# Graph attention and graph convolution over 8 batches: row norms through x (W G), and adjacency masks on GpSimd

**Trace summary.** The page is one execution under the profiler, slowest core; times in us unless marked ns, Lnnn a source line. Parts: engine busy times, 40 slices in busy tenths (PEclk is TensorE's granted clock), DMA queues, the critical chain, the costliest instruction groups (busy, mean ns, idle before and its releaser), DMA issues.

```text
span 447.2 us, 13669 instructions
## 1 busy us (share of the span) xinstructions
PE 412.2 (92%) x5632; PEld 326.5 (73%) x5632; DVE 381.0 (85%) x857; ACT 254.4 (57%) x416; POOL 105.3 (24%) x161
## 2 busy tenths in 40 slices
PE   8698799999999999899998999999998999887992
PEld 8597698867977598676987679775987758474841
DVE  1579898988899988998899988999789979998833
ACT  2286556565547656486655656466664854457242
POOL 0201010320112610333112700135103421026162
PEclk9799999999999999999999999999999999999998
DMA  6969349998797679997899959998699557992311
GB/s 184 240 192 258 106 139 256 235 238 209 205 248 215 190 221 252 234 230 198 201 242 229 248 163 256 244 224 196 182 251 229 188 168 193 246 223 63 95 47 47
DMA packets 90749, 89.24 MB, mean 200 GB/s; under 512 B 8256, under 2 KB 82496, under 8 KB 90688
## 3 DMA queue, kind: packets, MB, share of 16 engines
q1 hardware_dynamic: 89712, 87.92, 79.8%
q10 hardware_dynamic: 976, 0.46, 0.5%
HBM read 84.15 MB, written 4.19 MB: 198 GB/s over the span
## 4 chain that ended last, share of the span: by engine, by line
PE 66%; DVE 24%; issue 5%; ACT 4%; POOL 1%; DVEq 0%; POOLq 0%
PE h_ps L394 19%; PE bank_u L408 16%; DVE masked L786 5%; DVE p_t L796 5%; DVE adj_t L807 4%; PE s_ps L364 4%; PE s_ps L370 3%; PE s_ps L371 3%; PE s_ps L374 3%; PE bank_e L318 3%; ACT score L571 3%; PE bank_e L408 2%; DVE xp_t L819 2%; PE bank_e L345 2%; PE bank_e L309 1%
## 5 line engine op out<-in xcount | busy, mean ns | idle before, releaser
L575 ACT ACTIVATE masked<-masked,neg_max 128x1024 f32<-128x1024 f32 x64 | 73.6, 1149 | 72.0 <-DVE neg_max L786 72.0
L786 DVE CUSTOM_DVE_ANT_0 masked<-score,masked 128x1024 f32<-128x1024 f32 x64 | 78.2, 1222 | 29.0 <-ACT score L571 28.4
L408 PE MATMUL bank_u<-adj_t,x 128*128 128x512 f32 x224 | 99.9, 593 | 0.4 <-DVE z L870 0.4
L394 PE MATMUL h_ps<-x_rep,p_t 32*128 32x129 f32 x3072 | 98.2, 274 | 1.8 <-issue 1.8
L394 PEld LDWEIGHTS h_ps<-x_rep,p_t 32*128 32x128 f32 x3072 | 90.7, 187 | 11.2 <-issue 10.5
L571 ACT ACTIVATE score<-s_ps 128x1024 f32<-128x1024 f32 x64 | 65.4, 1022 | 56.2 <-PE s_ps L374 41.4
L807 DVE STREAM_TRANSPOSE adj_t<-adj_quad 128x1024 f32<-128x1024 f32 x64 | 78.3, 1231 | 0.2
L796 DVE STREAM_TRANSPOSE p_t<-masked 128x1024 f32<-128x1024 f32 x64 | 77.7, 1214 | 0.7
L408 PEld LDWEIGHTS bank_u<-adj_t,x 128*128 128x128 f32 x224 | 40.9, 190 | 44.1 <-issue 43.0
L714 POOL TENSOR_SCALAR var_eps<-mv 128x4 f32<-128x4 f32 x32 | 10.0, 311 | 200.4 <-DVE mv L837 200.1
L708 POOL TENSOR_TENSOR rmag<-magsq,neg_half 128x4 f32<-128x4 f32 x16 | 19.6, 1255 | 127.8 <-DVE magsq L819 127.8
(11 more groups left out here) (98 smaller groups left out, 534.3 us busy)
## 6 DMA issues: line engine op xcount, KB each, us to landing
adj_nat<-in_adj_dram SPq DMA_DIRECT2D x64, 512.0 KB, 6.3
adj_quad<-in_adj_dram SPq DMA_DIRECT2D x256, 128.0 KB, 4.0
x_rep<-in_x_dram SPq DMA_DIRECT2D x96, 128.0 KB, 4.6
x_nat<-in_x_dram SPq DMA_DIRECT2D x30, 128.0 KB, 3.7
out_dram<-z SPq DMA_DIRECT2D x56, 64.0 KB, 2.0
out_dram<-x1b SPq DMA_DIRECT2D x6, 64.0 KB, 1.8
x_nat<-in_x_dram ACTq DMA_DIRECT2D x2, 128.0 KB, 3.4
b_sb<-in_L_gnn_bias_dram SPq DMA_DIRECT2D x2, 64.0 KB, 5.5
```

Of the source, the lines that this page charges most:

```text
L394: mm = pe.matmul(h_ps[:, a, 0:F + 1], p_t[group, half, (a + s) % Q * T + t, :], rows_x, start=(c == 0), stop=(c == C - 1))
L408: mm = pe.matmul(dst[:], x1[:, m, :], adj_t[:, (j * 2 + half) % RING, m, :], start=(m == 0), stop=(m == T - 1))
L575: nc.scalar.activation(masked[:, i % 2], masked[:, i % 2], ACT.Exp, scale=-1.0, bias=neg_max[:, j % 2, i:i + 1]).then_inc(exp_ready, 1)
L786: nc.vector.tensor_tensor_reduce(masked[:, i % 2], score[:, kept(i)], masked[:, i % 2], -1.0, TOP, ALU.add, ALU.min, neg_max[:, j % 2, i:i ...
```

**Old kernel.**

| what | value |
|---|---|
| median of three runs | 456.27 us (453.18 to 456.6) |
| the profiled execution's own time | 449.02 us |
| its span | 447.2 us |
| TensorE (PE) busy | 412.2 us, 92% |
| VectorE (DVE) busy | 381.0 us, 85% |
| ScalarE (ACT) busy | 254.4 us, 57% |
| GpSimd (POOL) busy | 105.3 us, 24% |
| mean transfer rate | 200 GB/s |
| chain that ended last, by engine | PE 66%, DVE 24%, issue 5%, ACT 4%, POOL 1% |

**Task.**

```python
# layer 0
Xp = einsum('bnf,fo->bno', x, W_a)
A = einsum('bno,bmo->bnm', Xp, Xp)
mag = norm(A, axis=2, keepdims=True)
A = A / (mag * swapaxes(mag, 1, 2))
e = where(A >= 0, A, -0.2 * A)
att = softmax(where(adj > 0, e, -9e15), axis=2)
h = elu(einsum('bnm,bmf->bnf', att, x) + bias0)
x1 = layernorm(x + h)
# layer 1
out = layernorm(x1 + einsum('bnm,bmo->bno', adj, x1 @ weight) + bias1)
```

**Change tried.** W_a is transposed once. In each batch TensorE forms W G from it and G, and the product whose rows are multiplied with x W is x^T's blocks times W G, in place of (x W)^T's blocks times G; the eight transposes of x W a batch, and their copies out of PSUM, are gone. The mask is made by GpSimd in the adjacency buffer itself, after the maximum of the row before, and VectorE joins scores and mask from there; the buffer's next load waits for that. In turn 4 the squares of the second half stand before the statistics, in batch 0 and in the last turn the adjacency transposes stand later, and near the end one projection stands before the attention.

```diff
-            def prep_xpT(j, g):
-                dst, full = open_bank(("xpT", j, g))
-                taken(("xp", j, g))
-                for t in range(HT):
-                    mm = pe.transpose(dst[:, t * P:(t + 1) * P], xp[:, g * HT + t, :], ident[:])
-                mm.then_inc(full, 1)
+            def prep_wT():
+                dst, full = open_bank(("wT", 0, 0))
+                pe.transpose(dst[:, 0:P], wa_sb[:], ident[:]).then_inc(full, 1)
+
+            def prep_wg(j):
+                dst, full = open_bank(("wg", j, 0))
+
+                taken(("wT", 0, 0))
+                taken(("gram", j, 0))
+                pe.matmul(dst[:, 0:F], w_t[:], gram[:], start=True, stop=True).then_inc(full, 1)
 
             def prep_y(j, g):
                 dst, full = open_bank(("y", j, g))
 
-                taken(("gram", j, 0))
-                taken(("xpT", j, g))
+                taken(("wg", j, 0))
                 for t in range(HT):
-                    mm = pe.matmul(dst[:, t * F:(t + 1) * F], xp_t[:, g * HT + t, :], gram[:], start=True, stop=True)
+                    mm = pe.matmul(dst[:, t * F:(t + 1) * F], xp_t[:, g * HT + t, :], wg[:], start=True, stop=True)
                 mm.then_inc(full, 1)
...
                     if i == 2:
+                        if nxt:
+                            prep_wg(j + 1)
                         attend(j - 1, 1, 18, C)
-                        if nxt:
-                            prep_xpT(j + 1, 0)
-                            prep_xpT(j + 1, 1)
...
+            project(B - 2, 0)
             attend(B - 1, 1, 0, C)
-            for half in range(2):
-                project(B - 2, half)
+            project(B - 2, 1)
...
                     leaky(j, i)
+                    if i == 2 and nxt:
+                        take(("wg", j + 1, 0), wg[:])
...
-                    if i == 2 and nxt:
-                        take_xpT(j + 1, 0)
...
+            def row_mask(k):
+
+                pool.wait_ge(nat_in[k % NAT], (k // NAT + 1) * 16)
+                if k > 1:
+                    pool.wait_ge(negv_ready, k)
+                nc.gpsimd.tensor_scalar(adj_nat[:, k % NAT], adj_nat[:, k % NAT], 0.0, MASKED, ALU.is_le, ALU.mult
+                                        ).then_inc(mask_ready, 1)
...
             for j in range(B):
                 last, old, nxt = j > 1, j > 0, j + 1 < B
                 for i in range(T):
+                    if 2 <= j * T + i + 1 < B * T:
+                        row_mask(j * T + i + 1)
                     if i == 0 and old:
                         inverse_std(0, j - 1, 0)
...
-            def row_mask(j, i):
+            def mask_and_max(j, i):
                 k = j * T + i
-                dve.wait_ge(nat_in[k % NAT], (k // NAT + 1) * 16)
+                dve.wait_ge(leaky_ready, k + 1)
+
+                dve.wait_ge(mask_ready, k + 1)
                 if k >= 2:
 
                     dve.wait_ge(pt_ready, k - 1)
-                nc.vector.tensor_scalar(masked[:, i % 2], adj_nat[:, k % NAT], 0.0, MASKED, ALU.is_le, ALU.mult
-                                        ).then_inc(mask_ready, 1)
-
-            def mask_and_max(j, i):
-                dve.wait_ge(leaky_ready, j * T + i + 1)
-                dve.wait_ge(mask_ready, j * T + i + 1)
-                nc.vector.tensor_tensor_reduce(masked[:, i % 2], score[:, kept(i)], masked[:, i % 2],
+                nc.vector.tensor_tensor_reduce(masked[:, i % 2], score[:, kept(i)], adj_nat[:, k % NAT],
                                                -1.0, TOP, ALU.add, ALU.min, neg_max[:, j % 2, i:i + 1]
                                                ).then_inc(negv_ready, 1)
...
-                        sp.wait_ge(mask_ready, k + 1)
+                        sp.wait_ge(negv_ready, k + 1)
                         load_nat(k + NAT)
...
                     if i == 4:
+                        if nxt:
+                            norm_squares(j + 1, 1)
                         statistics(h, 0, j - 1, 1)
-                        if nxt:
-                            norm_squares(j + 1, 1)
```

More of the change, by code:

```diff
@@ L54, in gnn_kernel @@
     uses = {b: [] for b in ("e", "u", "h0", "h1", "h2", "h3", "s0", "s1")}
-    for b, item in (("e", ("xT", 0, 0)), ("u", ("xT", 0, 1)), ("h0", ("xp", 0, 0)), ("h1", ("xp", 0, 1)), ("h2", ("gram", 0, 0)),
-                    ("e", ("xpT", 0, 0)), ("u", ("xpT", 0, 1)), ("h0", ("y", 0, 0)), ("h1", ("y", 0, 1)),
+    for b, item in (("e", ("xT", 0, 0)), ("u", ("xT", 0, 1)), ("h0", ("xp", 0, 0)), ("h1", ("xp", 0, 1)), ("h3", ("wT", 0, 0)),
+                    ("h2", ("gram", 0, 0)), ("e", ("wg", 0, 0)), ("h0", ("y", 0, 0)), ("h1", ("y", 0, 1)),
                     ("h2", ("xsT", 0, 0)), ("h3", ("xsT", 0, 1))):
@@ L62, in gnn_kernel @@
         if k == 1:
-            uses["e"].extend((("xT", k, 0), ("xp", k, 0), ("gram", k, 0), ("xpT", k, 0), ("y", k, 0), ("xsT", k, 0)))
-            uses["u"].extend((("xT", k, 1), ("xp", k, 1), ("xpT", k, 1), ("y", k, 1), ("xsT", k, 1)))
+            uses["e"].extend((("xT", k, 0), ("xp", k, 0), ("gram", k, 0), ("wg", k, 0), ("y", k, 0), ("xsT", k, 0)))
+            uses["u"].extend((("xT", k, 1), ("xp", k, 1), ("y", k, 1), ("xsT", k, 1)))
             continue
         if k < B:
-            uses["e"].extend((("xT", k, 0), ("xp", k, 0), ("gram", k, 0), ("xpT", k, 0), ("y", k, 0), ("y", k, 1)))
+            uses["e"].extend((("xT", k, 0), ("xp", k, 0), ("gram", k, 0), ("wg", k, 0), ("y", k, 0), ("y", k, 1)))
             uses["u"].extend((("xT", k, 1), ("xp", k, 1)))
@@ L73, in gnn_kernel @@
         if k < B:
-            uses["u"].append(("xpT", k, 1))
             uses["e"].extend((("xsT", k, 0), ("xsT", k, 1)))
@@ L120, in gnn_kernel @@
         gram = sb("gram", [P, F])
+        w_t = sb("w_t", [F, F])
+        wg = sb("wg", [P, F])
         xs_hi = sb("xs_hi", [P, 2, N], F32R)
@@ L436, in _ @@
             pe.wait_ge(wa_in, 16)
+            prep_wT()
             for g in range(2):
                 prep_xp(0, g)
-            prep_xpT(0, 0)
             prep_gram(0)
-            prep_xpT(0, 1)
+            prep_wg(0)
             for g in range(2):
@@ L457, in _ @@
                 if i == 3:
-                    prep_xpT(1, 0)
-                    prep_xpT(1, 1)
+                    prep_wg(1)
                 if i == 4:
@@ L538, in take @@
                 src = bank[b]
-                if item[0] == "gram":
+                if item[0] in ("gram", "wT", "wg"):
                     src = src[:, 0:F]
@@ L549, in take_xp @@
                 take(("xp", j, g), xp[:, g * HT:(g + 1) * HT, :])
-            def take_xpT(j, g):
-                take(("xpT", j, g), xp_t[:, g * HT:(g + 1) * HT, :])
             def scale_xp(j, g):
@@ L605, in _ @@
             take_xT(0, 0)
+            take(("wT", 0, 0), w_t[:])
             take_xp(0, 0)
-            take_xpT(0, 0)
             take(("gram", 0, 0), gram[:])
+            take(("wg", 0, 0), wg[:])
             scale_xp(0, 0)
@@ L628, in _ @@
                 if i == 3:
-                    take_xpT(1, 0)
-                    take_xpT(1, 1)
+                    take(("wg", 1, 0), wg[:])
                 if i in (5, 6):
@@ L644, in _ @@
                         take(("gram", j + 1, 0), gram[:])
-                    if i == 3 and nxt:
-                        take_xpT(j + 1, 1)
                     if i in (6, 7) and nxt:
@@ L734, in add_bias1 @@
                                         ).then_inc(x1b_ready, 1)
+            def row_mask(k):
[4 more added lines that the diff above has]
+                                        ).then_inc(mask_ready, 1)
+            row_mask(0)
             for g in range(2):
                 inverse_norm(0, g)
+            row_mask(1)
             for j in range(B):
@@ L884, in _ @@
             take(("xp", 0, 1), xp[:, HT:T, :])
-            take(("xpT", 0, 1), xp_t[:, HT:T, :])
             for g in range(2):
                 norm_squares(0, g)
-            row_mask(0, 0)
             dve.wait_ge(rmag_ready, 2)
@@ L897, in _ @@
             for i in range(T):
-                if i == 0:
-                    row_mask(0, 1)
                 mask_and_max(0, i)
@@ L904, in _ @@
                     transpose_p(0, i - 1)
-                    row_mask((i + 1) // T, (i + 1) % T)
                 if i in (4, 5):
                     norm_squares(1, i - 4)
-                for m in turns[i]:
-                    transpose_adj(m)
             split_xsT(1, 1)
@@ L912, in _ @@
             finish_attention(0, 0)
+            for m in turns[T - 1]:
+                transpose_adj(m)
             for j in range(1, B):
@@ L916, in _ @@
                 for i in range(T):
[L917 to L920, removed]
                     mask_and_max(j, i)
@@ L933, in _ @@
                     if i == 4:
-                        statistics(h, 0, j - 1, 1)
                         if nxt:
                             norm_squares(j + 1, 1)
+                        statistics(h, 0, j - 1, 1)
```

(7 more changed lines are left out.)

**After the run.** New time over old: 1.0514, so slower.

The change made the kernel slower: 474.20 us median (473.33 to 476.25, 4 runs) against 454.73 us (452.02 to 456.6, 4 runs) before, a ratio of 1.0514 with a 95% interval of [1.0455, 1.0573]. The time lies 31 us above the predicted 443 us and beyond the top of the range, 452 us.

The account below looks back on a forecast made before the run. TensorE was taken to bound the middle batches, busy 50.14 of 52.00 us. TensorE's savings -6, VectorE's relief -8 and GpSimd's mask +1 summed to -13 us, so 443 us, 434 to 452 us with 8 chances in 10.

Parts of the forecast that it names:

- the price of the mask: GpSimd's mask was taken at 1.5 to 2.5 us, from its 128x1024 addition at 2492 ns, the nearest row.
- loop of mask and maximum: At most 4.0 us a row: well under the middle's 6.5 us, over batch 0's 3.3 us.
- counted +1 us: Added cost of GpSimd's mask: its loop in batch 0, loads one row later, and powers between masks; +1 us.
- The powers between the masks: GpSimd's powers stand between its masks; named within the +1 us, with no size of their own.
- term of 8 us from VectorE's relief: VectorE loses 5.5 us of masks a batch; 1.3 us of TensorE's 1.86 us waits go, in six batches, 8 us.
- term for TensorE: Eight transposes a batch go, one multiplication for W G comes back: 0.74 us a batch, 6 us in eight.
- strongest way to the other side: GpSimd's comparison costs 5 us, the loop 6.5 us, over 7 us a row with powers and bias additions; kernel 470 us.

**Why the prediction was wrong.**

**Main cause: GpSimd makes a 128x1024 mask in 3.67 us on average, where VectorE took 0.69 us, and the mask stands in series with the row maximum on VectorE.** With the masks back on VectorE and everything else of the change kept, the kernel took 448.1 us instead of 474.2 us: the move costs 26 us, and the rest of the change gains about 6 us on the kernel before, measured beside it at 453.8 us. With GpSimd's mask cut to half its columns, 1.96 us, the kernel took 453.9 us, with the same list and the same hand-overs between engines.

**The step that failed** was the price of the mask. The prediction took 1.5 to 2.5 us, from GpSimd's 128x1024 addition at 2.49 us, "with two inputs where the mask has one". One input was not cheaper: two operations, a comparison and a multiplication, on one input took 3.67 us beside 2.35 us for one addition of two. An input count is no price, and the table of rows had no operation of that kind on GpSimd to read it from. The loop of mask and maximum was named rightly, but it came out at 5.15 us a turn (a turn is one block of 128 rows) and not at 4.0 us at most. Batch 0, where the first turns had taken 3.3 us, went from 34.6 to 46.5 us against a counted +1 us. That term was too small even by the prediction's own bound, which sets a loop of 4.0 us against turns of 3.3 us: 0.7 us a turn, 5.6 us over eight such turns. With only batch 0's masks on VectorE the kernel took 459.3 us, 14.9 us less than with all on GpSimd.

**The powers between the masks**, which GpSimd takes to turn squares into norms, were named and not summed. In two turns of batch 0 the mask stands behind a power that waits for squares which VectorE makes only after the previous maximum, and those turns take 8.1 us in place of 4.0 and 4.3 us. They lose 7.9 us, more than the 5.5 us of the three turns that only the loop lengthens. Letting masks start without waiting for the maximum gave 464.1 us, and left these two turns at 8.1 us: the order of GpSimd's list holds them, not the wait.

**What the loop should not have hurt, the middle batches, grew too**, by 8.2 us over six in the two traces, though the loop of 5 us is below the 6.5 us of a turn. Two things are seen there. First, GpSimd makes a mask, then the bias addition, and VectorE's next maximum falls on the addition. The timeline of the changed kernel from 163.9 us:

```profile
164.00 2.36 POOL L731 TENSOR_TENSOR x1b<-x,b_sb 128x1024 f32<-128x1024 f32 x1
...
164.17 3.27 DVE L792 CUSTOM_DVE_ANT_0 masked<-score,adj_nat 128x1024 f32<-128x1024 f32 x1 [1.12 <-ACT score L571]
```

The maximum takes 3.27 us in place of 1.22 us, and seven of the 64 took 1.69 to 3.27 us. Before, the addition had ended (147.58 + 2.38 us) by the time the maximum began at 151.00 us. Second, in the attention of these six batches TensorE stood still for 7.7 us in all while waiting for no engine, and not at all in those six before the change. That is nearly the whole 8.2 us, but it is a sum over one trace of each kernel. How the 8.2 us divide between the two, GpSimd's longer list and the scatter between executions was not isolated. With only batch 0's masks on VectorE the kernel still took 11.2 us more than with all of them there, so the other 56 masks do cost time. The Trainium skill, in "SBUF — State Buffer", section "SBUF: two separate sides", says that VectorE and GpSimd share one pair of ports, which an instruction of VectorE with two SBUF inputs needs as well. By that rule the trace agrees for the addition: the maximum ends 1.08 us after the addition does (167.44 and 166.36 us).

**The term of 8 us from VectorE's relief was wrong in its own right.** The prediction held that most of TensorE's waits of 1.86 us a batch, all for VectorE, would go with VectorE's load and the earlier squares. The wait for the squares did go, from 5.0 us in the whole kernel to none, with the masks on VectorE as well; the one for transposed weights fell from 9.0 to 6.0 us only with the masks left out. Yet other waits took their place. With the masks left out altogether, so that VectorE is relieved and GpSimd free, the kernel took 450.1 us, no less than the 448.1 us with the masks on VectorE. TensorE then waited 12.1 us in the attention for no engine, against 1.8 us before the change and 5.6 us with the masks on VectorE. With the loaded row blocks halved as well, this wait was 0.0 us, a middle batch 50.3 us, and the kernel took 434.6 us; TensorE's idle time in a middle batch was then 0.9 us, 1.0 us less than before the change, not far from the 1.3 us counted. So the step that failed here was that nothing else would hold TensorE once VectorE did not. The transfers, which the prediction did not count, were at a mean share of 0.93 of the 16 engines in the very batch that it read as TensorE's.

**Right in kind was the term for TensorE.** Eight transposes for one multiplication were counted at 0.74 us a batch, 6 us in all. With the masks on VectorE, TensorE's busy time fell by 0.52 us and a middle batch by 0.59 us, which is 4 to 5 us in eight. By its medians the kernel gained 5.8 us, but that holds the new orders and the mask in place as well, so that it comes so near to 6 us is partly luck. The strongest way to the other side gave 470 us, near the 474.2 us measured, and had 9 chances in 100 together with all other slower outcomes. It came near by another sum: it took a mask of 5 us and over 7 us for every turn, where a mask took 3.67 us and a middle turn 6.6 us, and more of the loss lay in batch 0's turns.

**Open:** from the last maximum to the end the kernel took 44.6 us against 38.5 us before, and 41.7 us still with the masks on VectorE. So about half of that growth belongs to something else in the change, perhaps the orders near the end; this was not tried. TensorE's granted clock in that stretch was 0.95 before, 0.87 after and 0.89 with the masks on VectorE, so a part of the growth may be TensorE's work at the lower clock.

**What to carry to other kernels.**

Before work moves to an idle engine, read its price there from a row of the same operation, not from one with as many inputs. Put it into the shortest turn of the program, together with everything that waits in that engine's list ahead of it, rather than into the average turn. Before an engine at 85% is relieved, look at the transfers too: here the gain of a relieved VectorE appeared only once the loads had been made smaller.

**What the runs showed of the hardware.**

- GpSimd: 3.67 us on average (3.63 us undisturbed) for a comparison and a multiplication on 128x1024 float32, 1.96 us for 128x512, 2.35 us for an addition of two 128x1024 inputs.
- VectorE's instruction with two SBUF inputs was held up by GpSimd unequally: 3.27 us beside the addition, 1.65 to 1.96 us beside a mask, 1.22 us alone; a 128x512 one took 1.41 us beside a mask and 0.69 us alone. What counts is when it starts. In the kernel without GpSimd's wait all fifteen slowed maxima beside a mask began 0.16 to 0.47 us after a mask did, and ended 2.1 us after the mask's start; those that began 0.8 us after it or later took 1.2 to 1.3 us. In the changed kernel a 128x512 instruction that began 0.6 us after a mask took 0.97 us, one that began 1.6 us after it 0.69 us. So the mask held VectorE up for about its first 0.9 us (an estimate: 2.1 less 1.2 us), the addition to its end. In the page of the Trainium skill named above, "SBUF — State Buffer", the same section calls the shared pair an exclusive lock for a whole instruction; beside a mask of 3.63 us no such hold is seen, and the measurement decides.
- TensorE can wait up to 2.6 us in mid-stretch for nothing but, it seems, its own instructions, at places 5, 6 or 11 times about 253 recorded instructions apart, while the data queue is full. The Trainium skill, in "Runtime: NRT & Kernel Launch", section "Instruction fetch mechanics", says that instructions come in blocks of 256 by a queue of their own, and that the cost is mostly hidden. The 44 packets, one for every 254 recorded instructions, and the spacing of 252 to 255 agree with the block to about 1%, if the rest are instructions that the profile does not list, which is not shown; the cost was not hidden here, 12.1 us in one run.
- TensorE's granted clock was 0.82 in the changed kernel's batch 0, where TensorE was idle for a third of the time, and 1.00 in the same batch with its masks on VectorE.
